# Every fourth unit of a selective scan: its input product formed on GpSimd from a broadcast row, its decay written to PSUM

### Which function is being tuned?

```python
def step(h, inp):                       # layer 0; layer 1 has the same form
    x_t, dt_t, B_t, C_t = inp
    dA = jnp.exp(dt_t[:, :, None] * A[None])
    h = h * dA + dt_t[:, :, None] * B_t[:, None, :] * x_t[:, :, None]
    y = jnp.einsum('bin,bn->bi', h, C_t)
    return (h, y)
...
x = x + s * g          # s: mixer of layernorm(x), g: silu of the experts' output; twice
```

### Which lines change?

In every unit with k % 4 == 3, the B row is broadcast by a DMA into the fourth decay buffer (`decay[3]`), three steps ahead and after the scan that last read it. GpSimd multiplies it by u in place, two steps ahead and before its own weighting of that step. ScalarE writes that unit's decay into the PSUM pair `b_ps[1]`, one step ahead, at the start of its step and after the scan two units before. TensorE forms no B for such a unit and VectorE does no inject: it scans with the decay from PSUM and the product from SBUF. The DRAM copy holds the rows of B beside those of C, and one gating step (`S_Z`) moves from 12 to 11.

```diff
-        c_dram = [nc.dram_tensor(f"c_rows{q}", (NS, LEN), F32, kind="Internal").ap() for q in range(2)]
+        bc_dram = [nc.dram_tensor(f"bc_rows{q}", (2 * NS, LEN), F32, kind="Internal").ap() for q in range(2)]
...
-        S_GATE, S_Z = (6, 2), (12, 18)
+        S_GATE, S_Z = (6, 2), (11, 18)
...
+        def by_pool(k):
+            return k % 4 == 3
+        pool_inject = decay[3]
+        def sp_b_row(sp, g, k, p):
+            kb = k + 3
+            if not none(g, kb) and kb < UNITS and by_pool(kb):
+                at_least(sp, scanned, count(g, kb) - 4)
+                n = kb % NS
+                sp.dma_start(pool_inject[:, :], bc_dram[p][n:n + 1, :].to_broadcast([P, LEN])).then_inc(b_row_in, 16)
+        def act_pool_decay(act, g, k, p, like):
+            ka = k + 1
+            if not none(g, ka) and ka < UNITS and by_pool(ka):
+                c, n = divmod(ka, NS)
+                act.wait_ge(scanned, count(g, ka) - 2)
+                act.activation(b_ps[ka % 2][:, :], dt[p][:, c, :], ACT.Exp, scale=A[layer_at(like)][:, c, n:n + 1])\
+                    .then_inc(pool_decay_ready, 1)
+        def pool_inject_of(pool, g, k):
+            kp = k + 2
+            if kp < UNITS and by_pool(kp):
+                c = kp // NS
...
+                pool.wait_ge(b_row_in, 16 * pool_count(g, kp))
+                pool.tensor_tensor(pool_inject[:, :], u[:, c, :], pool_inject[:, :], ALU.mult).then_inc(pool_inject_ready, 1)
...
         def pe_b(pe, g, k, p):
             gb, kb = unit(g, k, -1)
-            if not none(gb, kb):
+            if not none(gb, kb) and not by_pool(kb):
...
         def dve_inject(dve, g, k):
-            if none(g, k):
+            if none(g, k) or by_pool(k):
                 return
...
         def dve_scan(dve, g, k):
...
+            if by_pool(k):
+                at_least(dve, weighted_ready, count(g, k) - 2)
+                dve.wait_ge(pool_inject_ready, pool_count(g, k))
+                dve.wait_ge(pool_decay_ready, pool_count(g, k))
+                dve.tensor_tensor_scan(hs[k % 2][:, :], b_ps[k % 2][:, :], pool_inject[:, :], 0.0, ALU.mult, ALU.add)\
+                    .then_inc(scanned, 1)
+                return
...
             def body(g, like):                 # SyncE
                 for k in range(UNITS):
+                    if 0 <= like < 2 * SEQS:
+                        sp_b_row(sp, g, k, like % 2)
                     sp_core(sp, g, k, like % 2, like)
...
             def body(g, like):                 # ScalarE
                 for k in range(UNITS):
+                    if 0 <= like < 2 * SEQS:
+                        act_pool_decay(act, g, k, like % 2, like)
...
                     if 0 <= like < 2 * SEQS:   # GpSimd
+                        pool_inject_of(pool, g, k)
                         pool_core(pool, g, k)
```

More of the change, by code:

```diff
@@ L193, in build @@
         c_in = [sem(f"c_in{j}") for j in range(4)]
-        decay_ready = sem("decay_ready")
+        decay_ready, pool_decay_ready = sem("decay_ready"), sem("pool_decay_ready")
+        b_row_in, pool_inject_ready = sem("b_row_in"), sem("pool_inject_ready")
         inject_ready = sem("inject_ready")
@@ L451, in sp_front @@
                 sp.wait_ge(rows_ready, 2 * g + 2)
-                sp.dma_start(c_dram[q], proj_rows[r + NS:r + 2 * NS, :]).then_inc(c_stored, 16)
+                sp.dma_start(bc_dram[q], proj_rows[r:r + 2 * NS, :]).then_inc(c_stored, 16)
             if layer == 1 and k == UNITS - 1:
@@ L631, in act_front @@
                     at_least(act, c_stored, 16 * g)
-                    at_least(act, b_ready, UNITS * (g - 1))
+                    at_least(act, b_ready, (UNITS - UNITS // 4) * (g - 1))
                 cols = slice(t * HALF, (t + 1) * HALF)
@@ L855, in c_count, with own_count, pool_count @@
             return 16 * (g * (UNITS // 4) + k // 4 + 1)
+        def by_pool(k):
+            return k % 4 == 3
+        def own_count(g, k):
+            return g * (UNITS - UNITS // 4) + (k + 1) - (k + 1) // 4
+        def pool_count(g, k):
+            return g * (UNITS // 4) + k // 4 + 1
+        pool_inject = decay[3]
[16 more added lines that the diff above has]
+                c = kp // NS
+                if kp == 3:
+                    pool.wait_ge(u_ready, g + 1)
+                if kp == NS + 3:
+                    pool.wait_ge(u_rest, g + 1)
+                pool.wait_ge(b_row_in, 16 * pool_count(g, kp))
+                pool.tensor_tensor(pool_inject[:, :], u[:, c, :], pool_inject[:, :], ALU.mult).then_inc(pool_inject_ready, 1)
         def sp_core(sp, g, k, p, like):
@@ L864, in sp_core @@
                 n = kc % NS
-                sp.dma_start(c_sb[kc % 4][:, :], c_dram[side][n:n + 1, :].to_broadcast([P, LEN])).then_inc(c_in[kc % 4], 16)
+                sp.dma_start(c_sb[kc % 4][:, :], bc_dram[side][NS + n:NS + n + 1, :].to_broadcast([P, LEN])).then_inc(c_in[kc % 4], 16)
         def pe_b(pe, g, k, p):
             gb, kb = unit(g, k, -1)
-            if not none(gb, kb):
+            if not none(gb, kb) and not by_pool(kb):
                 side = p if kb else 1 - p
@@ L901, in act_core @@
             ga, ka = unit(g, k, -AHEAD)
-            if not none(ga, ka) and not (like == -1 and k < UNITS - AHEAD):
+            if not none(ga, ka) and not (like == -1 and k < UNITS - AHEAD) and not by_pool(ka):
                 own = ka >= AHEAD
@@ L924, in dve_inject @@
                 dve.wait_ge(u_rest, g + 1)
-            dve.wait_ge(decay_ready, count(g, k))
+            dve.wait_ge(decay_ready, own_count(g, k))
             if k not in POOL_BEHIND:
                 at_least(dve, weighted_ready, count(g, k) - 2)
-            dve.wait_ge(b_ready, count(g, k))
+            dve.wait_ge(b_ready, own_count(g, k))
             dve.tensor_tensor(b_ps[k % 2][:, :], u[:, c, :], b_ps[k % 2][:, :], ALU.mult).then_inc(inject_ready, 1)
@@ L933, in dve_scan @@
                 return
+            if by_pool(k):
[5 more added lines that the diff above has]
+                return
             if k in POOL_BEHIND:
                 at_least(dve, weighted_ready, count(g, k) - 2)
-            dve.wait_ge(inject_ready, count(g, k))
+            dve.wait_ge(inject_ready, own_count(g, k))
             dve.tensor_tensor_scan(hs[k % 2][:, :], decay[k % 4][:, :], b_ps[k % 2][:, :], 0.0, ALU.mult, ALU.add)\
```

### Where does the old version spend its time?

The page is one execution under the profiler, slowest core; times in us unless marked ns, Lnnn a source line. Parts: engine busy times, 40 slices in busy tenths (PEclk is TensorE's granted clock), DMA queues, the critical chain, the costliest instruction groups (busy, mean ns, idle before and its releaser), DMA issues.

```text
span 2497.0 us, 33904 instructions
## 1 busy us (share of the span) xinstructions
PE 1993.4 (80%) x10936; PEld 1438.6 (58%) x10936; DVE 2243.1 (90%) x2395; ACT 1366.3 (55%) x2242; POOL 1567.8 (63%) x740
## 2 busy tenths in 40 slices
PE   6787868878887868777686986978879878798686
PEld 3455646555555646555564765756656566576575
DVE  3699999999999999999998889988898899888995
ACT  3555555546455555546466474574654745647452
POOL 0456666656666666667666666656666566576764
PEclk9897989989897989989698997988979979899787
DMA  1333434334443434334465665646655656566573
GB/s 42 117 132 126 140 116 147 128 119 146 134 136 127 140 115 149 129 121 160 154 216 170 194 219 161 212 163 188 216 168 179 208 175 198 167 203 200 183 236 113
DMA packets 189111, 396.16 MB, mean 159 GB/s; under 512 B 20801, under 2 KB 105089, under 8 KB 188929
## 3 DMA queue, kind: packets, MB, share of 16 engines
q1 hardware_dynamic: 182880, 384.63, 47.9%
q0 software_dynamic: 4096, 8.40, 1.1%
q10 hardware_dynamic: 1952, 0.87, 0.1%
HBM read 370.36 MB, written 23.46 MB: 158 GB/s over the span
## 4 chain that ended last, share of the span: by engine, by line
issue 34%; POOL 27%; PE 18%; DVE 17%; DMA 2%; ACT 1%; POOLq 1%; DVEq 0%; SPq 0%; ACTq 0%
POOL weighted L944 20%; DVE hs L937 6%; DVE b_ps L929 5%; PE y_ps L896 4%; PE side_ps L493 4%; POOL sorted_x L433 2%; POOL sp_t L960 2%; PE b_ps L878 2%; DMA block_x<-sorted_x 1%; POOL g_tok L438 1%; PE side_ps L546 1%; PE side_ps L380 1%; PE side_ps L390 1%; PE side_ps L525 1%; DVE stats L692 1%
## 5 line engine op out<-in xcount | busy, mean ns | idle before, releaser
L944 POOL TENSOR_TENSOR weighted<-hs,c_sb 128x1024 f32<-128x1024 f32 x512 | 1222.3, 2389 | 798.7 <-DVE hs L937 788.4
L937 DVE TENSOR_TENSOR_SCAN hs<-decay,b_ps 128x1024 f32<-128x1024 f32 x512 | 1168.6, 2282 | 23.6 <-POOL weighted L944 3.0
L929 DVE TENSOR_TENSOR b_ps<-u,b_ps 128x1024 f32<-128x1024 f32 x512 | 620.1, 1211 | 136.1 <-PE b_ps L878 125.7
L896 PE MATMUL y_ps<-ident,weighted 128*128 128x128 f32 x4096 | 623.9, 303 | 6.4 <-POOL weighted L944 5.7
L896 PEld LDWEIGHTS y_ps<-ident,weighted 128*128 128x128 f32 x4096 | 556.6, 158 | 96.8 <-issue 31.0
L912 ACT ACTIVATE decay<-dt,A 128x1024 f32<-128x1024 f32 x512 | 585.2, 1146 | 48.1 <-DVE hs L937 47.9
L878 PE MATMUL b_ps<-parts,spread 96*128 96x512 bf16 x1024 | 342.4, 419 | 185.7 <-DVE hs L937 185.4
L878 PEld LDWEIGHTS b_ps<-parts,spread 96*128 96x128 bf16 x1024 | 89.0, 104 | 338.0 <-DVE hs L937 228.8
L493 PE MATMUL side_ps<-xnT,conv_mm 128*128 128x512 f32 x512 | 244.2, 622 | 1.6 <-ACT xnT L584 0.8
L588 ACT ACTIVATE xl<-side_ps,conv_b 128x512 f32<-128x512 f32 x64 | 44.0, 688 | 212.4 <-PE side_ps L493 212.4
L493 PEld LDWEIGHTS side_ps<-xnT,conv_mm 128*128 128x128 f32 x512 | 97.3, 200 | 106.4 <-issue 101.1
(11 more groups left out here) (167 smaller groups left out, 2824.1 us busy)
## 6 DMA issues: line engine op xcount, KB each, us to landing
c_sb<-c_rows SPq DMA_DIRECT2D x512, 512.0 KB, 3.8
expert<-in_experts SPq DMA_DIRECT2D x120, 578.0 KB, 4.8
block_x<-sorted_x SPq DMA_DIRECT2D x120, 64.0 KB, 3.6
sorted_y<-block_y SPq DMA_DIRECT2D x120, 64.0 KB, 3.6
x_tok<-in_x SPq DMA_DIRECT2D x8, 512.0 KB, 4.5
x_back<-in_x SPq DMA_DIRECT2D x8, 512.0 KB, 5.9
x<-x_back SPq DMA_DIRECT2D x8, 512.0 KB, 3.4
x_tok<-x SPq DMA_DIRECT2D x8, 512.0 KB, 4.7
```

The source lines that it names most:

```text
L896: mm = pe.matmul(y_ps[:, cols], weighted[kr % 4][:, cols], ident[:, :], is_transpose=True, start=(layer == 1 and n == 0 and j % 4 == 0), s ...
L929: dve.tensor_tensor(b_ps[k % 2][:, :], u[:, c, :], b_ps[k % 2][:, :], ALU.mult).then_inc(inject_ready, 1)
L937: dve.tensor_tensor_scan(hs[k % 2][:, :], decay[k % 4][:, :], b_ps[k % 2][:, :], 0.0, ALU.mult, ALU.add)\
L944: pool.tensor_tensor(weighted[k % 4][:, :], hs[k % 2][:, :], c_sb[k % 4][:, :], ALU.mult)\
```

### How long did it take before?

| | before |
|---|---|
| median of 3 runs | 2,491.98 us (2,490.94 to 2,493.33) |
| profiled execution, its own time | 2,498.79 us |
| its span in the trace | 2,497.0 us |
| busy: TensorE, VectorE | 1,993.4 us (80%), 2,243.1 us (90%) |
| busy: ScalarE, GpSimd | 1,366.3 us (55%), 1,567.8 us (63%) |
| DMA moved | 396.16 MB, mean 159 GB/s |
| chain that ended last, largest lines | GpSimd weighted 20%, VectorE scan 6%, VectorE inject 5% |

### What was expected?

The prediction took VectorE to bound the kernel where the change acts: 2,492 - 155 (injects) + 35 (late weightings) + 20 (late B) = about 2,392 us, range 2,345 to 2,450.

### Faster or slower?

Run time went up by 3.1%.

The changed kernel takes 2,574.22 us (median of 4 runs, 2,569.2 to 2,579.32); the kernel before, beside it on the same chip, 2,492.65 us. The ratio is 1.0313, 95% interval 1.0288 to 1.0338: about 80 us slower, where 100 us faster was forecast.

A forecast was written before the change was run, and what follows sets the result against it.

The forecast's parts named there:

- 155 us of its injects come off: VectorE, where the change acts: one inject in four leaves the binding engine, 128 x 1.211 = 155 us.
- only makes some weightings late: GpSimd's product precedes the second unit's weighting in each group of four, delaying the fourth scan: 35 us given back.
- TensorE's B, late for some injects: Second layer: TensorE is already late for some injects; a shorter period exposes more of it, put at 20 us.
- GpSimd at 1,874 us would stay below VectorE: GpSimd over the kernel: 128 added products, 306 us, raise its busy time from 1,568 to 1,874 us, below VectorE.
- the dense stretches: Where injects start 3.44 us apart: 0.4 us lost per group, 51 us if every group is dense, 35 us counted.
- The way to slower that was named: B rows late behind block transfers, ScalarE's early wait holding TensorE's banks: 1.6 us per group, 2,542 us; slower 0.13.

### Why was the prediction wrong?

The prediction was 2,392 us, with 83% for faster; the kernel took 2,574 us. It said: VectorE is the limit wherever the change acts, so 155 us of its injects come off; GpSimd's product fits beside VectorE's work and only makes some weightings late, which gives back 35 us; TensorE's B, late for some injects, gives back 20 us. Measured piece by piece, with the kernel before at about 2,494 us:

| piece | how it was measured | effect |
|---|---|---|
| the inject removed from every fourth unit | left out alone: 2,443.6 us, ratio 0.9788 | -53 us |
| the rest without the product (row by DMA, decay into PSUM, no B from TensorE, the moved gating step) | the change with its product cut to one column: 2,463.4 us, ratio 0.987, less the line above | +20 us |
| GpSimd's product | the change, ratio 1.0313, less that | +111 us |
| sum | | +78 us |

Each ratio is known to about 0.3%, so each line is uncertain by some 10 us. Two steps of the prediction failed: the saving was 53 us and not 155, and the product cost 111 us and not 35. That the third amount agrees, 20 us forecast and 20 measured, is luck: the forecast meant late B, and with the injects left out alone the waits for B were already 35 us longer, inside the first line.

**The main cause is GpSimd's product: it costs 111 us, three times the 35 us allowed for it, and it falls on a saving that is a third of the one counted.** Added alone to the kernel before, a product in the same place made that kernel slower by 2.6% (2,556 us), although GpSimd had 799 us of waits there.

**Why the product costs so much.** The prediction compared busy times: GpSimd at 1,874 us would stay below VectorE. The busy time was right (1,897.8 us measured), the conclusion was not, since a product takes time from VectorE when VectorE works with two operands from SBUF: the two engines take turns. The prediction put this at nothing; in the profiled executions longer VectorE operations are 52 of the 95 us by which the product lengthened the span, 47 of them in two operations. One, on 128x8 elements, finishes the layer norm. It took 2,305 ns in the median instead of 154, ending with the product beside which it ran; with the product cut to one column it took 153 ns. The other, on 128x1024, took 35.9 us in all and 19.4 us with one column (33.1 us in the kernel before, where it fell beside GpSimd's weightings). VectorE's inject, which has one operand in PSUM, took 1,206 ns before and after. The Trainium skill, in "SBUF — State Buffer", section "Who interferes with whom", says that a VectorE instruction with two SBUF inputs contends with a GpSimd instruction that reads SBUF; by that rule the small operation waits for the product and the inject does not, and the trace agrees with both (2,305 and 1,206 ns).

In layer 0 the turns stood on the critical path in two of the 32 steps of a pass: from scan end to scan end, steps 25 and 29 grew from 8.32 and 5.87 us to 10.54 and 8.02 us, nearly a product's 2.37 us each; with only the product cut to one column they took 8.48 and 5.87 us. With the two units whose products fall there given back, and 96 products left, the kernel took 2,522 us; with two other units given back it took 2,565 us. So one quarter of the products, those at these two steps, made some 50 us of the loss, although their injects came back to VectorE.

The other part of the price are waits. Scans waited 57.8 us for weightings, and 15.5 us with the product cut to one column: 42 us. This the prediction had seen, and put at 35 us; the size was about right, but of the 44.6 us that the new scans waited 36 us came in layer 1, and not, as it was argued, in the dense stretches.

**Why the saving was a third.** The step "VectorE bounds the kernel where the change acts, so 155 us come off" is the one that was mis-sized most: left out alone, the injects were worth 53 us. VectorE is busy 90% of the span, but that is an average: it is the limit in a stretch of layer 0 where unit follows unit in 3.44 us, and not in every step. In the profiled execution with the injects left out, 109 of the 155 us did not come off the span. Waits for B took 35 us of them, waits for weightings 25 us and other waits some 15 us. By the last 34 us VectorE's busy time fell less than the injects did, in part because its operations on SBUF now met GpSimd's weightings. In layer 1 the removal gained 6.2 us of 77 (by the scans' ends), and there the wait for B is the largest item: TensorE makes B in program order between side work, and has two PSUM buffers for it. Units 23 and 24 of layer 1 show it, in the mean of its eight passes: before, their scans ended 6.00 and 4.60 us after the one ahead, with the injects left out alone 4.66 and 5.78 us, in the changed kernel 4.11 and 7.73 us. What unit 23 gained, unit 24 mostly waited off, and in the changed kernel more than that. The timeline of the changed kernel there (start, duration, idle before and releaser):

```profile
1676.07 1.90 PE L526 MATMUL side_ps<-xl,bc_w 128*32 128x512 f32 x4 [1.96 <-ACT parts L637]
...
1677.91 0.61 PE L919 MATMUL b_ps<-parts,spread 96*128 96x512 bf16 x2
...
1678.62 1.23 DVE L970 TENSOR_TENSOR b_ps<-u,b_ps 128x1024 f32<-128x1024 f32 x1 [4.51 <-PE b_ps L919]
```

The inject waits 4.51 us for B, which stands behind a side matmul, which waited for ScalarE's copy. The evidence lay in the rows before: the 126 us of injects waiting for B were read as a small loss to be added to, not as the sign of steps with another limit, and they grew to 188 us.

**The way to slower that was named** (2,542 us, by B rows that come late and by ScalarE's early wait) was not the one that came. GpSimd waited 34.4 us in all for rows, in 31 of 128 products, and 38.8 us with the product cut to one column. With the decay's write and its wait moved behind ScalarE's side work the kernel took 2,611 us, so that move saves nothing: the scans then waited 157.5 us for the decay instead of 12.0 us.

**What stays open.** The 20 us of the rest were not divided between the row, SyncE's order and the moment of ScalarE's decay. TensorE's clock was not held apart from the product. Its mean granted clock in the profiled executions, as a share of 2.4 GHz, was 0.869 before, 0.866 with the injects left out, 0.861 with one column, 0.848 in the changed kernel, and 0.849 with the product added alone. In this last kernel TensorE's unchanged work was busy 2,024.4 us instead of 1,993.4, and the injects waited 147 us for B instead of 126. So the clock hardly bears on the small saving, but part of the product's price may have come by that way. In the changed kernel the product raised the injects' waits for B by 9 us only (178.8 to 188.0 us); what a slower TensorE cost elsewhere was not measured.

### What carries over to other kernels?

An idle engine is free only if the work given to it takes nothing from the busy one: look in the trace at operations of the busy engine that run beside it, small ones above all, and at where the operands lie. Before counting what a bound engine is relieved of, leave that work out in a trial run: here 155 us of busy time were worth 53 us. A wait for another engine inside a 90% busy span is a step with another limit, and time saved ahead of it can be waited off there, as in unit 24 here (4.60 us before, 5.78 us with the injects left out).

### What was not expected of the hardware?

GpSimd's instructions and those of VectorE with two SBUF operands took turns by whole instructions, in both directions: the 128x1024 product took 2,367 ns in the median and up to 4,490 ns, an operation of VectorE on eight elements per partition up to 2,314 ns. One SBUF input was no protection in every case: a TENSOR_SCALAR of VectorE on 128x8 elements took 171 ns beside a gather and up to 2,166 ns beside a weighting, ending with it. The product cut to one column took 190 ns in the median and up to 2,321 ns:

```profile
L896 POOL TENSOR_TENSOR decay<-u,decay x128: 179/190/2321, 102.5 to 2435.5; 128x1 f32<-128x1 f32 x128
```

The scan, with its decay in SBUF and B in PSUM or the other way round, kept its 2.28 us beside all of this (2,261 to 2,292 ns in the changed kernel).
